# Eight-core fusion kernel: the filter stage's front, the order of the layers and the scale of the experts rearranged

### What is the reference?

```python
# 1. filter: a kernel of 1024 steps for 2 x 128 channels per core, with 64 complex states
dtA = A * dt[:, None]                        # A = -exp(inv_A_real) + 1j * A_imag
Cc = B * C * (jnp.exp(dtA) - 1.0) / A
K = 2.0 * jnp.einsum('chn,hnl->chl', Cc, jnp.exp(dtA[:, :, None] * ell)).real
h = jnp.concatenate([K, txt], axis=1)        # 256 rows of 1024 per batch entry
# 2. four layers on layernorm(h) @ Win.T + bin
y = silu(layernorm(h1)); y = sconv(y, ...)   # a rotated running sum over the 256 rows
h1 = h1 + y * scl
h1 = h1 + silu(layernorm(h1) @ w1.T + b1) @ w2.T + b2
h = h + layernorm(h1) @ Wout.T + bout
# 3. experts on x = layernorm(h)
weights, selected = jax.lax.top_k(x @ gate_w.T, 2)   # then softmax over the two
result = x @ base_w.T + base_b + 2 * sum(weights * (x @ lora_A) @ lora_B)
out = h + result
```

### What was edited?

- Filter: the first quarter's product for the turns is made on POOL, not on DVE. The value exp(x) comes from ACT's table of powers, which drops a reciprocal and three small operations of DVE; ACT also squares the half-angle's sine. ACT issues four of the early loads, and does the projection's two passes after the first sines. The first steps of the rotation tables and the first states stand at the end of POOL's list.
- Layers: POOL's rotation steps stand in other steps, the row biases are loaded one by one and added at other places; in steps of even number PE does the whole feed-forward product after the mixing product; DVE's share of the weights' split stands at the end of those steps. PE's filler before the turn is 6 products, not 8.
- Experts: the rows are transposed without being normalized. Each row's mean is taken away beforehand, from a mean of the output weights over columns (ACT sums) multiplied with the rows on PE (`level`); ACT adds it back later. The reciprocal deviation is applied in the gate's difference and in the last sum. In the first tile PE does base chunks 2 and 3 before the low-rank turn, and the first tile's transposes stand among the last unit's products.

```diff
...
             for k in range(2):
                 for part in (RE, IM):
                     sp.dma_start(c_in_sb[part, k], tok_c[k]).then_inc(c_in, 16)
-            sp.dma_start(win[:], win_n).then_inc(win_in, 16)
-            sp.dma_start(bin_sb[:], bin_).then_inc(win_in, 16)
             for b in range(BATCH):
                 sp.dma_start(row[:, 2 * b + 1], txt[b]).then_inc(text_in[b], 16)
             sp.dma_start(b1_sb[:], b1).then_inc(ffn_in, 16)
...
-                double(pool, step, rot, rotation_products, slice(0, DEPTH), 1, EARLY)
 
             def first_states():
...
             def tables(q):
                 at = slice(q * H_CHUNK, (q + 1) * H_CHUNK)
                 if q == 0:
-                    pool.wait_ge(mag_made, NJ)
+                    pool.wait_ge(grown, 1)
+                    pool.wait_ge(mag_made, NJ - 1)
                 else:
                     pool.wait_ge(x2_made, PER_CHUNK * q)
                 pool.wait_ge(trig_made, TRIGS * q + SIN_MADE)
...
             pool.wait_ge(consts, CONSTS)
+            pool.wait_ge(dve_small, R_TURNS)
+            pool.tensor_tensor(turns[:], small[:, TURN_RHO, 0:H_CHUNK].unsqueeze(2).to_broadcast([P, H_CHUNK, NJ]),
+                               powers[:].unsqueeze(1).to_broadcast([P, H_CHUNK, NJ]), ALU.mult).then_inc(turns_steps, 1)
             mixer_tables()
             for q in range(N_CHUNK):
                 tables(q)
...
                         expand_x(n)
+            double(pool, step, rot, rotation_products, slice(0, DEPTH), 1, EARLY)
             double(pool, step, rot, rotation_products, slice(0, EARLY_LAYERS), EARLY, SEQ // 4)
-            first_states()
             row_rstd(0, slice(0, BATCH))
             row_rstd(1, slice(BATCH, BATCH + 1))
+            first_states()
...
             assert CLAMPED == R_CLAMPED
-            settle(1)
-            turns_of(0)
+            issue(dve.reciprocal(S(Q), S(A2)))
             dve.wait_ge(act_small, 3)
-            issue(dve.tensor_scalar(S(OMT), S(T), -1.0, 1.0, ALU.mult, ALU.add))
-            dve.wait_ge(turns_steps, 1)
-            dve.tensor_scalar(whole_turns, turns[:], ROUND, None, ALU.add).then_inc(rounded, 1)
-            settle(0)
-            issue(dve.reciprocal(S(Q), S(OMT)))
-            part_of_turn(0)
-            settle(0)
-            issue(dve.scalar_tensor_tensor(S(EM1), S(T), 2.0, S(Q), ALU.mult, ALU.mult))
+            dve.wait_ge(grown, 1)
+            issue(dve.scalar_tensor_tensor(S(EM1), E, 1.0, S(T), ALU.add, ALU.mult))
             dve.tensor_scalar(center[:], ident[:], -1.0 / DIM, None, ALU.add).then_inc(center_made, 1)
-            settle(0)
-            issue(dve.tensor_scalar(S(E), S(EM1), 1.0, None, ALU.add))
-            issue(dve.reciprocal(S(Q), S(A2)))
 
             wide = lambda k: k.unsqueeze(1).to_broadcast([P, 2, TOK])
             wider = lambda k: k.unsqueeze(1).unsqueeze(3).to_broadcast([P, 2, TOK, BATCH])
             a_c, w_r, w_i = second_ps[:, 0:2], second_ps[:, 2], second_ps[:, 3]
             issue(dve.tensor_tensor(a_c, wide(S(AR)), c_ab, ALU.mult))
             issue(dve.tensor_tensor(pair[:], wide(p_im), c_ab, ALU.mult))
+            dve.wait_ge(turns_steps, 1)
+            dve.tensor_scalar(whole_turns, turns[:], ROUND, None, ALU.add).then_inc(rounded, 1)
             settle(0)
...
-            dve.wait_ge(act_small, 5)
-            mul(TA, S(S2), S(S2))
-            mul(EI, S(EI), S(E))
+            dve.wait_ge(act_small, 6)
+            mul(EI, S(EI), E)
+            mul(TA, S(TA), E)
             settle(1)
-            mul(TA, S(TA), S(E))
-            settle(0)
             issue(dve.tensor_tensor(both[:], wider(S(EI)), hs_ps, ALU.mult))
+            settle(1)
             issue(dve.scalar_tensor_tensor(S(ER_), S(TA), -2.0, S(EM1), ALU.mult, ALU.add))
             settle(0)
             issue(dve.tensor_tensor(first_ps, wider(S(ER_)), hs_ps, ALU.mult))
...
         @block.scalar
         def _(act):
-            X, THETA, K, R, RHO, DT, EAR, T, OMT, EM1, E, S2, ER_, EI = range(14)
+            X, THETA, K, R, RHO, DT, EAR, T, EM1, S2, TA, ER_, EI = range(13)
+            act.dma_start(par[RE], tok_a).then_inc(par_in, 16)
             act.wait_ge(consts, CONSTS)
             act.activation(warm[:], half_pi[:], ACT.Exp)
...
+            act.activation(mag[:, :, ONE], small[:, X], ACT.Exp).then_inc(grown, 1)
             for j, steps in enumerate(POWERS):
-                if steps > 0:
+                if steps > 0 and j != ONE:
                     act.activation(mag[:, :, j], small[:, X], ACT.Exp, scale=float(steps)).then_inc(mag_made, 1)
...
                 act.activation(bin_row[:], bin_ps, ACT.Copy).then_inc(bin_made, 1)
 
+            act.wait_ge(pool_small, 4)
+            act.activation(rate[:], ph[:, 2], ACT.Tanh)
+            act.wait_ge(dve_small, R_CLAMPED)
+            act.activation(small[:, S2], small[:, R], ACT.Sin, scale=0.5).then_inc(act_small, 1)
+            act.activation(small[:, EI], small[:, R], ACT.Sin).then_inc(act_small, 1)
+            act.wait_ge(act_small, 4)
+            act.activation(small[:, TA], small[:, S2], ACT.Square).then_inc(act_small, 1)
+            sines(0)
             act.wait_ge(win_in, 32)
             act.activation(winc[:].rearrange("p c d -> p (c d)"), win[:], ACT.Copy, scale=-1.0 / VOC, accum_out=win_mean[:]).then_inc(win_counted, 1)
             act.wait_ge(win_counted, 1)
             act.activation(win[:], win[:], ACT.Identity, bias=win_mean[:]).then_inc(win_centered, 1)
-            act.wait_ge(pool_small, 4)
-            act.activation(rate[:], ph[:, 2], ACT.Tanh)
-            act.wait_ge(dve_small, R_CLAMPED)
-            act.activation(small[:, EI], small[:, R], ACT.Sin).then_inc(act_small, 1)
-            act.activation(small[:, S2], small[:, R], ACT.Sin, scale=0.5).then_inc(act_small, 1)
-            sines(0)
+
+            def move_text(k):
+                act.wait_ge(text_turned, k + 1)
+                act.activation(xT[:, k // 2, 4 * (k % 2):4 * (k % 2) + 4], text_bank[k], ACT.Copy).then_inc(xT_moved, 1)
+
+            for k in range(2):
+                move_text(k)
             for k, bank in enumerate(winc_bank):
                 act.wait_ge(winc_done, k + 1)
                 act.activation(winc[:, 4 * k:4 * k + 4], bank, ACT.Copy).then_inc(winc_made, 1)
-            for k in range(2 * BATCH):
-                act.wait_ge(text_turned, k + 1)
-                act.activation(xT[:, k // 2, 4 * (k % 2):4 * (k % 2) + 4], text_bank[k], ACT.Copy).then_inc(xT_moved, 1)
+            for k in range(2, 2 * BATCH):
+                move_text(k)
             move_bin()
             round_turns(1)
...
         r_mv = buf("r_mv", [P, 2])
         r_ve = buf("r_ve", [P, 1])
-        r_rstd = buf("r_rstd", [P, 1])
-        xhat = winc[:].rearrange("p c d -> p (c d)")
+        r_rstd = buf("r_rstd", [P, TILES])
+        sums = buf("sums", [P, 4])
+        bias_mean, wout_mean = sums[:, 0:1], sums[:, 3:4]
...
         def _(sp):
+            def load_bias(k):
+                sp.dma_start(bias[:, k], row_bias[k:k + 1].to_broadcast([P, VOC])).then_inc(bias_in[k], 16)
+
             for n in range(LOADS):
+                if n == 1:
+                    load_bias(0)
                 if n == LOAD_RING - 1:
                     sp.wait_ge(weights_done, 1 + DEPTH)
...
             def biased_row(t):
                 pool.tensor_tensor(row[:, t], row[:, t], bias[:, 0], ALU.add).then_inc(row_b_made, 1)
 
-            def row_part(t):
+            def row_scale(t):
                 pool.wait_ge(r_ve_made, t + 1)
-                pool.wait_ge(xhat_made, free(t))
-                carry(pool)
-                pool.tensor_tensor(r_rstd[:], r_ve[:], minus_half[:, 0:1], ALU.pow).then_inc(r_rstd_made, 1)
-                pool.wait_ge(xhat_made, made(t, 1))
...
+                pool.tensor_tensor(r_rstd[:, t:t + 1], r_ve[:], minus_half[:, 0:1], ALU.pow).then_inc(r_rstd_made, 1)
+
+            def row_bias(t):
+                if t == 0:
+                    pool.wait_ge(bias_in[1], 16)
+                pool.wait_ge(row_level_made, t + 1)
                 pool.tensor_tensor(row[:, t], row[:, t], bias[:, 1], ALU.add).then_inc(h2_b_made, 1)
 
             def slot(t, p, after):
+                if t == 0:
+                    biased_row(TILES - 1)
                 if after > 0:
-                    row_part(t + 1)
+                    row_scale(t + 1)
+                    row_bias(t + 1)
...
-            late = {0: [(slice(EARLY_LAYERS, DEPTH), EARLY, 16), (slice(EARLY_LAYERS, DEPTH), 16, 32)],
-                    1: [(slice(EARLY_LAYERS, DEPTH), 32, 64), (slice(1, 2), 64, SEQ)],
-                    2: [(slice(2, DEPTH), 64, 128)],
-                    3: [(slice(2, 3), 128, SEQ)],
-                    4: [(slice(3, 4), 128, SEQ)]}
+            late = {0: [(slice(EARLY_LAYERS, DEPTH), EARLY, SEQ // 16), (slice(EARLY_LAYERS, DEPTH), SEQ // 16, SEQ // 4)],
```

(180 more changed lines are left out.)

30 lines of the change are left out of this document (19 added, 11 removed).

### What does the profiler show before the change?

The page is one execution under the profiler, slowest core; times in us unless marked ns, Lnnn a source line. Parts: engine busy times, 40 slices in busy tenths (PEclk is TensorE's granted clock), DMA queues, the critical chain, the costliest instruction groups (busy, mean ns, idle before and its releaser), DMA issues.

```text
span 218.8 us, 3582 instructions; the slowest of 8 cores (218.1 to 218.8 us)
## 1 busy us (share of the span) xinstructions
PE 184.2 (84%) x1182; PEld 162.4 (74%) x1182; DVE 142.1 (65%) x321; ACT 114.7 (52%) x297; POOL 128.5 (59%) x211
## 2 busy tenths in 40 slices
PE   0055379889995988999999999898799999999993
PEld 0044279888995876798898898787688888788882
DVE  0899999988994666458459658387734734734502
ACT  2999676979854459888688685633210010010000
POOL 3866879999982349989989989725140050050000
PEclk9999659999999999999999999999999999999999
DMA  2796000000000740319544000000002001001102
GB/s 83 186 306 211 1 1 3 0 0 3 0 0 0 269 132 1 95 42 279 182 125 140 0 3 1 0 3 1 0 0 98 0 0 72 27 0 48 48 0 96
DMA packets 4385, 13.45 MB, mean 61 GB/s; under 512 B 912, under 2 KB 1296, under 8 KB 4112
## 3 DMA queue, kind: packets, MB, share of 16 engines
q1 hardware_dynamic: 4368, 13.24, 19.4%
HBM read 11.14 MB, written 2.10 MB: 61 GB/s over the span
## 4 chain that ended last, share of the span: by engine, by line
PE 46%; POOL 9%; issue 5%; DVE 4%; ACT 3%; POOLq 0%; DVEq 0%; ACTq 0%
PE banks L1515 24%; PE banks L1475 5%; PE banks L1487 4%; POOL rotation_products L105 3%; POOL l_rstd L1013 3%; PE banks L1546 2%; PE banks L1445 2%; PE banks L1428 2%; PE banks L1424 2%; PE banks L1532 2%; PE banks L1453 1%; ACT squares L1300 1%; PE banks L1544 1%; POOL wf L1018 1%; DVE xn L1099 1%
## 5 line engine op out<-in xcount | busy, mean ns | idle before, releaser
L737 PE MATMUL k_ps<-xs,ys 128*128 128x128 f32 (+1 forms) x256 | 32.3, 288 | 5.1 <-POOL ys L382 4.1
L1515 PE MATMUL banks<-wf,x_hi 128*128 128x512 f32 x128 | 36.3, 400 | 0.0
L737 PEld LDWEIGHTS k_ps<-xs,ys 128*128 128x128 f32 x256 | 31.5, 205 | 5.9 <-issue 5.7
L1515 PEld LDWEIGHTS banks<-wf,x_hi 128*128 128x128 f32 x128 | 23.2, 189 | 5.0
L1031 POOL TENSOR_TENSOR r_rstd<-r_ve,minus_half 128x1 f32<-128x1 f32 x4 | 2.2, 552 | 33.5 <-DVE r_ve L1200 33.5
L1515 PE MATMUL banks<-wf,x_lo 128*128 128x512 f32 x64 | 20.8, 395 | 0.0
L382 POOL TENSOR_TENSOR ys<-w_im,n 128x512 f32<-128x512 f32 x16 | 17.2, 1079 | 0.6
L1018 POOL TENSOR_TENSOR wf<-wf_raw,wf 128x472 fp32r<-128x472 f32 x14 | 17.2, 1252 | 0.5 <-POOL rot L108 0.5
L1331 ACT ACTIVATE s<-banks,b_sb 128x256 f32<-128x256 f32 x32 | 14.2, 475 | 4.5 <-PE banks L1475 4.5
L1475 PE MATMUL banks<-y2l,w 128*128 128x256 f32 x64 | 15.8, 389 | 0.8 <-ACT y2l L1322 0.4
L1300 ACT ACTIVATE squares<-banks,eps_part 128x128 f32<-128x128 f32 x36 | 13.0, 366 | 6.3 <-PE banks L1487 2.6
(11 more groups left out here) (214 smaller groups left out, 448.4 us busy)
## 6 DMA issues: line engine op xcount, KB each, us to landing
wf_raw<-in_experts SPq DMA_DIRECT2D x6, 708.0 KB, 4.7
out<-row SPq DMA_DIRECT2D x8, 256.0 KB, 2.3
w_raw<-in_experts SPq DMA_DIRECT2D x2, 708.0 KB, 4.6
row<-in_txt SPq DMA_DIRECT2D x2, 512.0 KB, 7.3
w<-in_w_t SPq DMA_DIRECT2D x1, 1024.0 KB, 10.2
w_raw<-in_w_n SPq DMA_DIRECT2D x1, 1024.0 KB, 12.4
kT<-in_row_bias SPq DMA_DIRECT2D x2, 512.0 KB, 6.7
win_sb<-in_win_n SPq DMA_DIRECT2D x1, 512.0 KB, 5.0
```

The costliest lines, as they stand in the source:

```text
L737: mm = pe.matmul(to, y[:, r, part, h:h + 2].rearrange("p h b c -> p (h b c)"), x[:, r, h:h + heads].rearrange("p h b a -> p (h b a)"), sta ...
L1515: mm = pe.matmul(dst[:, half(h)], x, w, start=(start and k == 0), stop=(stop and k == 2))
```

### How long did it take before?

| what | us |
|---|---|
| median of 3 runs (lowest to highest) | 220.9 (220.57 to 221.51) |
| the profiled execution's own time | 220.6 |
| its span | 218.8 |
| busy PE, DVE, POOL, ACT | 184.2, 142.1, 128.5, 114.7 |
| filter stage, from the start to about | 71.5 |
| experts' first base product begins | 150.0 |

### Faster or slower?

Change in run time: +2.6%.

The changed kernel takes 226.09 us (median of 5 runs, 225.57 to 228.56) where the kernel before takes 220.65 us: the ratio is 1.0258, with a 95% interval of 1.0200 to 1.0316. It is slower by over 5 us, where 218.7 us were forecast.

A forecast was written before the change was run, and what follows sets the result against it. Three stretches, each with its own bound: filter front +0.5, filter end +1.0, layers -1.3, experts -2.1, sum -1.9 us; an earlier first quarter may add 0.3 us: 218.7 us, from 220.9, range 216.2 to 221.4 us.

The forecast's parts named there:

- ACT's queue at the rounding: Filter front: second quarter's rounding on ACT waits behind projection passes, PE's centering and text moves; no gain, 0.5 us lost.
- strongest rival: Rounding on ACT 2 us later behind half-clock projection work, longer POOL rotation waits in first layers: 221.8 us; no separate chance.
- At a lower clock: Filter front: matmuls behind ACT's queue follow a longer idle time of PE, at a lower clock; within the 0.5 us lost.
- DVE's saving: Filter front: DVE loses 1.22 us product, 0.94 us reciprocal, three small operations (0.7 us); first tables could start nearly 3 us earlier.
- The end of the stage: Filter end: first states behind the last row scale, 1.6 us in all, delay all engines' next stage by 1 us.
- The layers: Sixteen passes cost 1.79 us; six filler products instead of eight save 0.45 us in three steps: 1.3 us gained.
- moved rotations: First layers: longer waits of POOL's rotations eat the rest, as part of the strongest way to the other side, 221.8 us.
- The first tile's entry: Experts: normalization of 0.82 us and filler of 0.45 us leave PE's way into the first tile; part of 2.4 us less.
- The experts: Wait of 1.22 us for the low-rank product is filled with another chunk; part of 2.4 us less.
- The level products: Experts: the level products take back 0.3 us of the 2.4 us gained.

### Why was the prediction wrong?

The forecast was 218.7 us with a chance of 0.15 for slower; the kernel took 226.09 us, against 220.65 us. **The main cause is the filter stage, which ends 3.3 us later (74.32 against 71.06 us, medians over the cores): with that stage alone put back as it was, the changed kernel took 222.65 us.** Three moves of little work do it, each measured alone on the kernel before: ACT's sines ahead of its two projection passes cost 1.3 us (ratio 1.0059), four loads moved to ACT's queue 1.1 us (1.0048), and POOL's first states behind the last row scale, with the first rotation steps late as well, 1.2 us (1.0056). The work taken off DVE gives 0.7 us back, alone (0.9969; the late rotation steps are in this run too). That makes 2.9 us, by the ratios; the stage costs 3.4 us by the difference of the two kernels, and what is left lies inside the uncertainty of the changed kernel's time (1.0200 to 1.0316). The other 1.9 us are in the layers and experts, where two additions of work to POOL hold up DVE and PE: with the old rotation steps and one bias addition moved a tile later as well, the kernel took 219.32 us.

- *ACT's queue at the rounding.* The prediction named the mechanism (ACT's rounding pass for the second quarter waits behind projection, centering and text moves) and put 0.5 us on it. This term was mis-sized: with the order alone the rounding came 1.65 us later and the kernel took 1.3 us more, since the sixteen centering products, which had run at 16 us beside the table load and the first sine, now had to follow all of the first quarter's sines, and took 3.75 us instead of 2.43 us after 5.21 us of idle time of PE. The prediction's strongest rival was this very rounding 2 us later, at 221.8 us. It came 2.4 us later (29.11 against 26.74 us), and the time lies 4.3 us above that rival's, which had neither the loads nor the gate's collision told below. "At a lower clock" is not what the records show: the products are slow, and the granted clock stands at 1.00. The sum had no gain at the rounding from DVE's saving; with ACT's old order the saving does reach the rounding, which then comes 0.8 us earlier.
- *The loads.* They were not in the sum at all; this is the missing step. Issued from two queues, the parameters arrive 0.5 us later in the median (5.69 against 5.17 us) and 0.9 us later on the worst core (6.38 against 5.49 us). In the profiled execution of the changed kernel two cores got them at 7.82 and 8.37 us; how much of that is chance is open, since with one queue two cores of one execution also waited, until 6.20 and 6.76 us. The whole front hangs on them, and the slowest core sets the time.
- *DVE's saving.* The first quarter's product takes 1.91 us on POOL instead of 1.22 us on DVE, and a DVE operation beside it takes 1.31 us instead of 0.33 us. The prediction counted the whole product as saved.
- *The end of the stage.* Predicted 1.0 us lost, measured 1.2 us, of which 0.9 us are the later entry into the layers. The rest was not foreseen: after the longer wait of PE, 2.19 us instead of 1.05 us, three cores ran the first projection products at a granted clock of 0.59 to 0.67 and lost 0.4 us more.
- *The layers.* A gain of 1.3 us by fewer filler products was forecast, from three steps in which PE was last; the chain of waits before passes through that filler in two steps only. No gain appeared: from the entry into the layers to the first tile's gate it is 81.88 us, not 81.37 us, although the first tile's way in that stretch got 1.3 us shorter. The prediction treated the moved rotations only as a risk. In the first step they delay POOL's scale, and PE's idle time grows from 1.25 to 1.65 us; after that, on two cores of the changed kernel, the eight hidden products take 3.5 to 3.6 us, not 2.0 us, at a granted clock of 0.59. With the rotations back the layers up to the last unit's hidden products still take 0.7 us more than before (71.94 against 71.24 us), 0.3 us of it for level products. In the step looked at, PE's filler ended 0.45 us earlier and PE then waited 0.57 us for DVE, 2.57 us in all both times. What costs the remaining 0.4 us was not tried.
- *The first tile's entry.* The normalization of 0.82 us and the filler of 0.45 us were to leave PE's way. From the last unit's hidden products to the first gate product it is 8.80 us, not 10.13 us: 1.33 us gained, as forecast. (With the wait of 1.22 us told next the three terms make 2.5 us, where the prediction wrote 2.4 us.)
- *The experts.* The wait of 1.22 us for the low-rank product was to be filled by another chunk. The chunk moved, but the wait became 1.64 us: the one-element difference of the gate took 1.89 us (before, as a plain subtraction, 0.16 us), since POOL's bias addition, which the change put into that tile, was running, and it ended with it. With the addition one tile later the same operation took 0.22 us, and the distance between the first two gates fell from 14.77 to 13.10 us (14.37 us before the change). So the term was right in size and missed a collision that the change itself made. The Trainium skill, page "SBUF — State Buffer", section "Who interferes with whom", says that a DVE instruction with two inputs in SBUF contends with a GpSimd instruction that reads SBUF, over a port that is locked by one of them at a time, and that issue order decides who blocks. By that rule the difference, issued second, lasts until the addition ends, and the trace agrees: on one core it ended at 161.73 us, POOL's addition at 161.71 us.
- *The level products.* The prediction took 0.3 us for all; measured are 0.28 us in each tile from the second gate on (16.82 to 17.10 us from gate to gate, which the profiles show for two distances), so 0.56 us in those two alone.

With the old filter stage, the old rotations and the moved addition the changed layers and experts take 219.32 us (0.9933): the forecast gain of 2.1 us in the experts and 1.3 us in the layers was worth 1.4 us in the end.

### What carries over to other kernels?

Work taken off the busiest engine is worth only what the next wait lets through: read which in-order queue the following step needs, and count what was moved ahead of that step in the queue, on the engine that answers (PE's products here), at the pace that it has after idle time. Before adding work to POOL at a new place, look at which small DVE operations of a critical chain read two SBUF operands at that time. Treat the first loads as part of the critical path: an earlier issue is no earlier landing. And before filler is cut, look at what PE would wait for next: here the wait took back what the shorter filler gave.

### What did the runs show of the hardware?

- A one-element DVE operation with its inputs in SBUF lasted 1.89 us while POOL worked on 128x1024 elements, and 0.22 us otherwise. A DVE operation over 128x128 elements lasted 1.31 us beside a POOL product over 128x1024, where one of its form lasted 0.33 us without.
- Parameters split over two queues landed after 3.1 to 3.9 us (ACT's) and 4.1 to 5.2 us (SP's) on the eight cores, with the next loads issued earlier; from one queue after 3.2 to 3.6 us. In one execution with one queue two cores needed 4.2 and 5.0 us.
- Sixteen products of 128 columns after 5 us of idle time took 234 ns each, against 152 ns right behind other products, while the granted clock stands at 1.00 in both stretches; why is left open.
- Cores with the same list and nearly the same idle time (1.54 and 1.56 busy us of 3.20) had a granted clock of 0.54 and 1.00 in the 3.7 us that followed, which costs the slower ones 1.0 us. After a wait of 2.2 us at the entry into the layers three of eight cores had a granted clock of 0.59 to 0.67 in the next 4.2 us, and sixteen products took 3.21 us on one of them, 1.95 us on a core at 1.00.
